# An adaLN block on one core: block maxima written by reductions, eps moved to GpSimd, modulation split in two, and new orders of work on four engines

## The chip, the cores and the metric

The kernel runs on one core of a Trainium2 chip. The metric is the time of one execution in microseconds (us) on the device. The kernel before took 376.43 us, the median of 3 runs (374.93 to 376.72). Below 374.5 us counts as faster and above 378.3 us as slower in what follows, since a change of half a per cent is about what a measurement of this kernel can tell.

## The reference

One transformer block on 8 sequences of 256 tokens with 128 channels: layer norm with a shift and a scale for each sequence, causal attention with 16 heads of 8 channels, a gated residual, and the same again around a mixture of 4 open experts (hidden size 704) of which each token takes two.

```python
mod = (_silu(L0_c) @ L0_wmod).reshape(L0_c.shape[0], 6, 1, -1)
sa, ca, ga, sb, cb, gb = (mod[:, 0], mod[:, 1], mod[:, 2], mod[:, 3], mod[:, 4], mod[:, 5])
ga = (2 * (ga >= 0) - 1) * jnp.maximum(jnp.abs(ga), 0.25)      # gb likewise
h = _layernorm(x, axis=-1) * (1 + ca) + sa
x = x + ga * _L0_attn_ref(h, L0_attn_Wqvk, L0_attn_Wo)         # causal softmax(q k / sqrt(128)) v, then Wo
h = _layernorm(x, axis=-1) * (1 + cb) + sb
x = x + gb * _L0_ffn_ref(h, ...)   # w2 (silu(h w1) * (h w3)), weighted by the top 2 of the gate's softmax
```

## The kernel before

Every engine runs a list of named steps written out by hand in the table `ORDER`, one text per engine; a word such as `mx.0.4` is a step (kind, sequence or pair, part), and a word of TensorE's list also names the PSUM bank that the result goes to (`pk.0.0@0`). An engine executes its list strictly in order, and each step first waits on semaphores: for its input, and on TensorE also for the bank to have been read (`free`). So the order of the work is set by these texts alone, and any step that waits holds up all that stands behind it on its engine.

There are three stages.

1. Setup, to about 15 us. Inputs arrive by DMA. GpSimd (POOL) writes constants in three parts (`const.0`, `const.1`, `const.2`, lines 465 to 502): identity, causal mask, the zeroed tile `peak`, and selectors for the gates and the expert shares. VectorE (DVE) takes the moments of the first tokens (`st1.0`, `moments`, lines 955 to 965) and adds eps to the variance (`veps`, L965); POOL raises it to the power -1/2 (`rs1`, L520). The modulation is six small products (`md`, L744 and L746), copied out by `mde` (lines 1054 to 1059).
2. Attention. For each sequence b: normalise on POOL (`xn1`), transpose (`xnT`), modulate on ScalarE (`hT`), cut into a high and a low part (`hThi` on ACT, `hTlo` on POOL), products to q and k (`qk`), spread over strips (`sp`, evacuated by `ev`), scores `sc` (L806 and L811), block maxima on DVE (`mx`, L1090), the maxima written into column 24 of each strip of `peak` (`mxc`, L1103 and L1104), transposed (`pk`, L823) and added to the q rows (`qm`, L1110), scores again (`ex`, L834) and exponentiated by ACT (`px`, L641), masked by POOL (`mk`, L534), weighted with v (`wg`, L850 and L854), transposed back (`bk`), divided (`bke`), `aT`, `wo`, residual `x1`. Then the second norm: `st2`, `rs2` (L539), `xn2`, `h2T`, `h2e`.
3. Experts, for pairs p of sequences: logits `lg` (L892), the choice on DVE (`rt1`, `rt2`, lines 985 to 1009) with an exponential on ACT between them (`rte`, L662), shares transposed (`sh`, L902); then for 22 units n the up products `g.p.n` and `u.p.n`, and the down product `d.p.n`, each as three products of 512 columns (lines 704 to 706), with `th`, `gl`, `hd`, `hh` and `hl` between. `g.0.0` needs all 12 weight pieces cut (`wc` on ACT, `wl` on POOL, L456) and both second norms of pair 0. From piece 4 on, SP's load of piece i waits until `wl` has cut piece i-4.

From `g.0.0` on, the attention of sequences 3 to 7 is interleaved with the experts. Ahead of it 45 products called `warm` (L731) multiply a constant and are read by nobody; they are the unread products.

```python
ins = nc.vector.bn_aggr(mv[:, k, i, :], stats[:, k, i % PTILES, :])          # moments, then veps by L965
nc.vector.tensor_copy(peak[:, 0, :, :, MAX_ROW], of_heads[:, :, :, 2])       # mxc, L1103
nc.vector.tensor_tensor(peak[:, 1, :, :, MAX_ROW], of_heads[:, :, :, 0], of_heads[:, :, :, 1],
                        ALU.max).then_inc(peak_ready, 1)                     # mxc, L1104
```

## Time and profile before

| | |
|---|---|
| median of 3 runs | 376.43 us (374.93 to 376.72) |
| the profiled execution | 376.75 us |
| its span, first to last instruction | 375.0 us |
| mean granted TensorE clock | 0.978 |
| TensorE (PE) busy | 343.4 us, 92% |
| its weight loads (PEld) | 252.4 us |
| VectorE (DVE) | 263.1 us, 70% |
| ScalarE (ACT) | 224.6 us, 60% |
| GpSimd (POOL) | 252.8 us, 67% |

The span is the profiled execution less 1.7 us around it. A busy time is the union of an engine's instructions; matmuls overlap, so a busy TensorE isn't one at its peak. In the chain that ended last, 76% of the span is TensorE's, 12% VectorE's, 4% GpSimd's and 3% ScalarE's. A granted clock of 1 is TensorE's upper level of 2.4 GHz, and 0.5 its lower of 1.2 GHz.

### The profile page before, as it was taken

Reading aid. Unit: us, or ns where it says so; the run is one execution under the profiler, and the core shown is the slowest. Engines: PE = TensorE matmul, PEld = TensorE weight load, DVE = VectorE, ACT = ScalarE, POOL = GpSimd, SP = SyncE. Lnnn points to the kernel's source line nnn. Section 1 sums busy time; section 2 is a strip of 40 time slices with the busy share of each in tenths; the row PEclk is TensorE's granted clock in tenths of the full one; section 3 lists DMA queues with packets and bytes.
Section 4 is the critical chain, followed back from the end, with each engine's and each line's share of the span. In section 5 each row is a group of like instructions: output and inputs, shape, how many; then the busy total and the mean of one; then the engine's idle time right before and its main releaser. Section 6 shows DMA issues by size and latency. Waiting matters only on the chain.

```text
span 375.0 us, 7020 instructions
## 1 busy us (share of the span) xinstructions
PE 343.4 (92%) x2523; PEld 252.4 (67%) x2523; DVE 263.1 (70%) x504; ACT 224.6 (60%) x376; POOL 252.8 (67%) x239
## 2 busy tenths in 40 slices
PE   0984989989999999999999999799999999999994
PEld 0663656666676676767767776576776777688782
DVE  5699376667787784887868758756787766765672
ACT  2650658575777548664875586458474665555651
POOL 9997472965579629466684667448685876575972
PEclk9998689999999999999999999999999999999998
DMA  8243020000000000000100000000010000100000
GB/s 248 89 120 104 17 72 3 2 2 2 0 3 0 3 2 0 2 0 2 31 1 2 0 2 2 1 3 3 0 30 0 0 2 1 29 2 0 0 2 28
DMA packets 9353, 7.53 MB, mean 20 GB/s; under 512 B 988, under 2 KB 8168, under 8 KB 9320
## 3 DMA queue, kind: packets, MB, share of 16 engines
q1 hardware_dynamic: 9152, 6.69, 6.1%
q8 instruction: 21, 0.34, 0.4%
q10 hardware_dynamic: 168, 0.40, 0.3%
q14 instruction: 12, 0.10, 0.1%
HBM read 6.04 MB, written 1.05 MB: 19 GB/s over the span
## 4 chain that ended last, share of the span: by engine, by line
PE 76%; DVE 12%; POOL 4%; ACT 3%; issue 3%; POOLq 0%; ACTq 0%; DVEq 0%
PE ps L704 17%; PE ps L705 15%; PE ps L706 15%; PE ps L850 4%; PE ps L834 3%; PE ps L806 3%; DVE blockmax L1090 3%; PE ps L811 3%; PE ps L731 3%; PE ps L823 2%; PE ps L716 2%; PE ps L854 2%; PE ps L864 2%; ACT probs L641 2%; PE ps L909 1%
## 5 line engine op out<-in xcount | busy, mean ns | idle before, releaser
L456 POOL TENSOR_TENSOR hid_lo<-work,hid_hi 128x512 fp32r<-128x512 f32 x88 | 112.7, 1295 | 47.2 <-ACT hid_hi L578 46.8
L1150 DVE SCALAR_TENSOR_TENSOR work<-work,ps 128x512 f32<-128x512 f32 x88 | 59.8, 684 | 36.0 <-ACT work L684 35.8
L578 ACT ACTIVATE hid_hi<-work 128x512 fp32r<-128x512 f32 x88 | 55.5, 632 | 31.9 <-PE ps L706 21.2
L684 ACT ACTIVATE work<-ps 128x512 f32<-128x512 f32 x88 | 52.4, 598 | 31.1 <-PE ps L706 28.0
L1161 DVE TENSOR_TENSOR work<-work,ps 128x512 f32<-128x512 f32 x88 | 59.8, 685 | 13.9 <-POOL work L559 4.3
L1090 DVE TENSOR_REDUCE blockmax<-ps 128x6 f32<-128x768 f32 x64 | 58.2, 950 | 14.8 <-PE ps L811 14.6
L641 ACT ACTIVATE probs<-ps 128x768 f32<-128x768 f32 x64 | 48.9, 811 | 18.7 <-PE ps L834 18.5
L534 POOL TENSOR_SCALAR_AFFINE_SELECT probs<-probs 128x1024 f32<-128x1024 f32 x32 | 35.3, 1104 | 31.7 <-ACT probs L641 31.3
L704 PE MATMUL ps<-h_hi,w_hi 128*128 128x512 f32 x96 | 40.7, 424 | 2.7 <-DVE blockmax L1090 2.2
L704 PE MATMUL ps<-hid_hi,w_hi 128*128 128x512 f32 x88 | 36.9, 420 | 1.4 <-POOL hid_lo L456 1.3
L705 PE MATMUL ps<-h_lo,w_hi 128*128 128x512 f32 x96 | 38.0, 396 | 0.0
L706 PE MATMUL ps<-h_hi,w_lo 128*128 128x512 f32 x96 | 38.0, 396 | 0.0
L705 PE MATMUL ps<-hid_lo,w_hi 128*128 128x512 f32 x88 | 34.8, 396 | 0.0
L706 PE MATMUL ps<-hid_hi,w_lo 128*128 128x512 f32 x88 | 34.8, 395 | 0.0
L704 PE MATMUL ps<-xw_hi,w_hi 128*128 128x512 f32 x80 | 33.8, 422 | 0.4 <-POOL xw_lo L456 0.4
L705 PE MATMUL ps<-xw_lo,w_hi 128*128 128x512 f32 x80 | 31.7, 396 | 0.0
L706 PE MATMUL ps<-xw_hi,w_lo 128*128 128x512 f32 x80 | 31.7, 396 | 0.0
L456 POOL TENSOR_TENSOR xw_lo<-work,xw_hi 128x512 fp32r<-128x512 f32 x16 | 20.7, 1293 | 11.2 <-ACT xw_hi L578 11.2
L578 ACT ACTIVATE oT<-ps 128x512 f32<-128x512 f32 x16 | 9.6, 598 | 28.4 <-PE ps L854 28.4
L461 POOL TENSOR_SCALAR xn<-x_sb,mv,rstd 128x128 f32<-128x128 f32 x30 | 23.8, 800 | 4.0 <-ACT hT L581 3.4
L704 PEld LDWEIGHTS ps<-h_hi,w_hi 128*128 128x128 f32 x96 | 18.0, 188 | 9.5 <-DVE blockmax L1090 2.7
L806 PE MATMUL ps<-causal_bf,ident_bf 128*128 128x256 bf16 x128 | 19.8, 278 | 4.7 <-issue 2.1
(156 smaller groups left out, 661.5 us busy)
## 6 DMA issues: line engine op xcount, KB each, us to landing
work<-in_L_ffn_w_dram SPq DMA_DIRECT2D x8, 320.0 KB, 3.1
work<-in_L_ffn_w_dram SPq DMA_DIRECT2D x4, 352.0 KB, 4.0
out_dram<-x_sb SPq DMA_DIRECT2D x4, 256.0 KB, 2.3
x_sb<-in_L_attn_h_dram SPq DMA_DIRECT2D x1, 768.0 KB, 7.1
oT<-in_L_wmod_dram ACTq DMA_DIRECT2D x1, 384.0 KB, 5.1
x_sb<-in_L_attn_h_dram SPq DMA_DIRECT2D x1, 256.0 KB, 3.0
work<-in_L_ffn_w_dram SPq DMA_DIRECT2D x8, 32.0 KB, 2.9
wqvk_sb<-in_L_attn_Wqvk_dram SPq DMA_DIRECT2D x1, 192.0 KB, 5.0
```

Of the source, the lines that this page charges most:

```text
L456: return nc.gpsimd.tensor_tensor(out, value, hi.bitcast(fp32), ALU.subtract)
L534: nc.gpsimd.affine_select(out=band, in_=band, compare_op=ALU.is_ge, fill=0.0, base=0, pattern=[[0, GROUP], [0, 2], [1, P]], channel_multip ...
L578: return nc.scalar.activation(out, in_, ACT.Copy)
L641: nc.scalar.activation(probs[:, g % 2, 2 * hp:2 * hp + 2, :], heads_of(src)[:, :, P:BANK], ACT.Exp, scale=SCORE_SCALE).then_inc(done, 1)
L684: nc.scalar.activation(ring[:, at % RING, :], src, ACT.Tanh, scale=0.5).then_inc(tanh_done, 1)
L704: nc.tensor.matmul(dst, w_hi, x_hi, start=start, stop=False)
L705: nc.tensor.matmul(dst, w_hi, x_lo, start=False, stop=False)
L706: return nc.tensor.matmul(dst, w_lo, x_hi, start=False, stop=stop)
L806: nc.tensor.matmul(heads[j][:, P:3 * P], ident_bf[:], causal_bf[:].rearrange("p i t -> p (i t)"), start=True, stop=True)
L1090: nc.vector.reduce_max(blockmax[:, 2 * u:2 * u + 2, :], heads_of(src)[:, :, 0:CAUSAL].rearrange("p h (n t) -> p h n t", t=P), AX.X).then_i ...
L1150: nc.vector.scalar_tensor_tensor(out=slot, in0=slot, scalar=1.0, in1=banks_of(("g", p, n)), op0=ALU.add, op1=ALU.mult).then_inc(read[place ...
L1161: nc.vector.tensor_tensor(slot, slot, src, ALU.mult).then_inc(done, 1)
```

## The change

- `mxc` writes both halves of the columns by `reduce_max` over the last axis, in place of a copy and an elementwise maximum.
- VectorE's `moments` ends with the aggregate; eps is added on GpSimd by a new helper, `inverse_root`, with a semaphore between it and the power. Two `then`/`ready` pairs on VectorE go, and one VectorE instruction per call.
- The modulation is two steps: `md` (shift and scale of the first norm) with `mde`, and `me` (the rest) with `mee`; `mod_ready` goes and the readers wait for these. The clamp of gb is a step of its own, `gbc`, ahead of `gac`.
- The constants are four parts: the gate's selector `one_batch` is `const.2`, and the shares' constants are `const.3`.
- The texts of `ORDER` for POOL, ACT, PE and DVE are new; SP's is not. There are 58 unread products in place of 45, all of them still ahead of `g.0.0`.

```diff
     "POOL":
-        "const.0 const.1 const.2 rs1.0 wqklo.0 sel.0 xn1.1 hTlo.0 wl.0 hTlo.1 wl.1 wl.2 rs1.1 xn1.2 rs1.2 xn1.3 "
+        "const.0 const.1 const.2 wqklo.0 rs1.0 const.3 xn1.1 hTlo.0 rs1.1 wl.0 hTlo.1 wl.1 xn1.2 xn1.3 wl.2 hTlo.2 "
...
+            def inverse_root(k, t):
+                roots[0] += 1
+                nc.gpsimd.tensor_scalar(veps[:, k, t], mv[:, k, t, 1], LN_EPS, None, ALU.add).then_inc(veps_ready, 1)
+                pool.wait_ge(veps_ready, roots[0])
+                return nc.gpsimd.tensor_tensor(rstd[:, k, t], veps[:, k, t], minus_half[:, 0:t.stop - t.start], ALU.pow)
...
+            def consts_of_gate():
+                nc.gpsimd.memset(one_batch[:], 0.0).then_inc(pool_const, 1)
+                pool.wait_ge(pool_const, 2)
+                nc.gpsimd.affine_select(out=one_batch[:], in_=one_batch[:], compare_op=ALU.not_equal, fill=1.0, base=0,
+                                        pattern=[[-1, NBATCH], [0, P]], channel_multiplier=1).then_inc(consts, 1)
+
             def consts_of_shares():
-                nc.gpsimd.memset(one_batch[:], 0.0).then_inc(pool_const, 1)
...
-                    for m in range(NMOD):
-                        if m != 2:
-                            nc.tensor.matmul(dst[:, m * NBATCH:(m + 1) * NBATCH], wmod_sb[:, m * D:(m + 1) * D],
-                                             cT[:], start=True, stop=True)
+                    for m in (0, 1):
+                        last = nc.tensor.matmul(dst[:, m * NBATCH:(m + 1) * NBATCH], wmod_sb[:, m * D:(m + 1) * D],
+                                                cT[:], start=True, stop=True)
+                    last.then_inc(done, 1)
+                elif kind == "me":
+                    dst, done = free(*step)
+                    for m in (3, 4, 5):
+                        nc.tensor.matmul(dst[:, m * NBATCH:(m + 1) * NBATCH], wmod_sb[:, m * D:(m + 1) * D],
+                                         cT[:], start=True, stop=True)
                     nc.tensor.matmul(dst[0:NBATCH, P:2 * P], cT[:], wmod_sb[:, 2 * D:3 * D], start=True,
                                      stop=True).then_inc(done, 1)
...
                 for i in range(first, first + n):
-                    ins = nc.vector.bn_aggr(mv[:, k, i, :], stats[:, k, i % PTILES, :])
-                then(ins)
-                ready()
-                t = slice(first, first + n)
-                return nc.vector.tensor_scalar_add(veps[:, k, t], mv[:, k, t, 1], LN_EPS)
+                    ins = nc.vector.bn_aggr(mv[:, k, i, :], stats[:, k, i, :])
+                return ins
...
                     of_heads = blockmax[:].rearrange("p (g j) n -> p g j n", g=GROUPS)[:, 2 * n:2 * n + 2, :, :]
-                    nc.vector.tensor_copy(peak[:, 0, :, :, MAX_ROW], of_heads[:, :, :, 2])
-                    nc.vector.tensor_tensor(peak[:, 1, :, :, MAX_ROW], of_heads[:, :, :, 0], of_heads[:, :, :, 1],
-                                            ALU.max).then_inc(peak_ready, 1)
+                    nc.vector.reduce_max(peak[:, 0, :, :, MAX_ROW], of_heads[:, :, :, 2:3], AX.X)
+                    nc.vector.reduce_max(peak[:, 1, :, :, MAX_ROW], of_heads[:, :, :, 0:2], AX.X
+                                         ).then_inc(peak_ready, 1)
```

The new orders at three places. First VectorE, up to the first `mxc` (the two rows on peak). Before, from the veps of `st1.1`:

```order
L965 TENSOR_SCALAR veps<-mv 128x4
L957 BN_STATS stats<-x_sb 128x6 x4
L961 BN_AGGR mv<-stats 128x2 x4
L965 TENSOR_SCALAR veps<-mv 128x4
L1074 TENSOR_TENSOR wo_gated<-wo_sb,ps 128x512 x2
L957 BN_STATS stats<-x_sb 128x6 x4
L961 BN_AGGR mv<-stats 128x2 x4
L965 TENSOR_SCALAR veps<-mv 128x4
L1086 TENSOR_TENSOR qk_lo<-ps,qk_hi 128x512
L1090 TENSOR_REDUCE blockmax<-ps 128x6 x5
L1103 COPY peak<-blockmax 128x8
L1104 TENSOR_TENSOR peak<-blockmax 128x8
```

and with the change, from `qklo.0` (qk_lo):

```order
L1104 TENSOR_TENSOR qk_lo<-ps,qk_hi 128x512
L973 BN_STATS stats<-x_sb 128x6 x4
L977 BN_AGGR mv<-stats 128x2 x4
L973 BN_STATS stats<-x_sb 128x6 x4
L977 BN_AGGR mv<-stats 128x2 x4
L1092 TENSOR_TENSOR wo_gated<-wo_sb,ps 128x512 x2
L1104 TENSOR_TENSOR qk_lo<-ps,qk_hi 128x512
L1108 TENSOR_REDUCE blockmax<-ps 128x6 x5
L1121 TENSOR_REDUCE peak<-blockmax 128x8
L1122 TENSOR_REDUCE peak<-blockmax 128x8
```

Before, `qklo.0` and `st1.1` stand ahead of these rows, and the moments `st1.2` and `st1.3` on either side of the fold (wo_gated). With the change `st1.1` is ahead of `qklo.0`, the other two stand ahead of the fold, none has a veps, and the columns of peak are two reductions.

Second TensorE, from the last scores `sc.0.3` (L806 and L811) to the first second scores `ex.0.0` (L834). Before:

```order
L806 MATMUL ps<-causal_bf,ident_bf 128x256 x4
L811 MATMUL ps<-qk_rows 128x256 x8
L823 MATMUL ps<-ident,peak 128x128 x4
L731 MATMUL ps<-spread 128x512 x4
L834 MATMUL ps<-qk_rows 128x256 x16
L731 MATMUL ps<-spread 128x512
L823 MATMUL ps<-ident,peak 128x128 x4
```

and with the change, from the last row of the spreading `sp.1` (qk_lo) and `qk.2` (hT) to `ex.0.0`:

```order
L807 MATMUL ps<-qk_lo,spread 128x256 x4
L715 MATMUL ps<-hT_hi,wqk_hi 128x256
L716 MATMUL ps<-hT_lo,wqk_hi 128x256
L717 MATMUL ps<-hT_hi,wqk_lo 128x256
L715 MATMUL ps<-hT_hi,wqk_hi 128x256
L716 MATMUL ps<-hT_lo,wqk_hi 128x256
L717 MATMUL ps<-hT_hi,wqk_lo 128x256
L839 MATMUL ps<-ident,peak 128x128 x4
L822 MATMUL ps<-causal_bf,ident_bf 128x256 x4
L827 MATMUL ps<-qk_rows 128x256 x8
L742 MATMUL ps<-spread 128x512 x5
L850 MATMUL ps<-qk_rows 128x256 x8
```

`sp.1` and `qk.2` have moved ahead of `pk.0.0` (peak), which now stands ahead of `sc.0.3`, and `ex.0.0` is behind five unread products where it was behind four.

Third GpSimd, around the first masks `mk.0.0` and `mk.0.1` (probs; w_lo are the weights' low parts `wl`). Before:

```order
L520 TENSOR_TENSOR rstd<-veps,minus_half 128x4
L456 TENSOR_TENSOR w_lo<-work,w_hi 128x640
L456 TENSOR_TENSOR w_lo<-work,w_hi 128x768
L456 TENSOR_TENSOR w_lo<-work,w_hi 128x640
L534 AFFINE_SELECT probs<-probs 128x4x256 x2
L456 TENSOR_TENSOR w_lo<-work,w_hi 128x768
```

and with the change:

```order
L472 TENSOR_TENSOR rstd<-veps,minus_half 128x4
L457 TENSOR_TENSOR w_lo<-work,w_hi 128x640
L457 TENSOR_TENSOR w_lo<-work,w_hi 128x768
L462 TENSOR_SCALAR xn<-x_sb,mv,rstd 128x128 x2
L457 TENSOR_TENSOR w_lo<-work,w_hi 128x640
L457 TENSOR_TENSOR w_lo<-work,w_hi 128x768
L543 AFFINE_SELECT probs<-probs 128x4x256 x2
```

The masks stand behind four weight pieces and a normalisation (`xn1.4`) now, and behind three pieces before.

## Rows read from the trace of the kernel before

**Rows 1.** The page: its head line, and two lines of its section 2 (40 slices).

```profile
span 375.0 us, 7020 instructions
...
PE   0984989989999999999999999799999999999994
...
PEclk9998689999999999999999999999999999999998
```

**Rows 2.** Timeline, 26 to 41 us (start, length, engine, line, operation, idle before).

```profile
30.97 4.33 DVE L1103 COPY peak<-blockmax 128x8 f32<-128x8 f32 x1
...
30.49 4.79 POOL L456 TENSOR_TENSOR w_lo<-work,w_hi 128x640 fp32r<-128x640 f32 x3
...
35.53 1.09 PE L823 MATMUL ps<-ident,peak 128*128 128x128 f32 x4 [4.20 <-DVE peak L1104]
...
36.27 2.06 PE L731 MATMUL ps<-spread 128*128 128x512 f32 x4
...
38.25 0.80 PE L834 MATMUL ps<-qk_rows 32*128 32x256 f32 x8
```

**Rows 3.** Instructions on the tile peak: minimum, median and longest in ns.

```profile
L1103 DVE COPY peak<-blockmax x16: 163/170/4333, 31.0 to 248.0; 128x8 f32<-128x8 f32 x16
...
L1104 DVE TENSOR_TENSOR peak<-blockmax x16: 159/168/1274, 35.2 to 248.1; 128x8 f32<-128x8 f32 x16
```

**Rows 4.** Timeline of VectorE and GpSimd, 18 to 22 us.

```profile
18.50 3.33 POOL L456 TENSOR_TENSOR w_lo<-work,w_hi 128x640 fp32r<-128x640 f32 x2
...
19.18 0.86 DVE L957 BATCH_NORM_STATS2 stats<-x_sb 128x6 f32<-128x128 f32 x4
...
20.07 0.38 DVE L961 BATCH_NORM_AGGREGATE mv<-stats 128x2 f32<-128x6 f32 x4
...
20.49 1.38 DVE L965 TENSOR_SCALAR veps<-mv 128x4 f32<-128x4 f32 x1
```

**Rows 5.** Instructions of line 992, a reduction with one operand in SBUF.

```profile
L992 DVE TENSOR_REDUCE rank<-above x4: 220/220/221, 93.2 to 280.5; 128x16 f32<-128x64 f32 x4
```

**Rows 6.** Timeline of GpSimd, 10 to 17 us.

```profile
10.80 1.03 POOL L520 TENSOR_TENSOR rstd<-veps,minus_half 128x4 f32<-128x4 f32 x1
...
13.30 1.64 POOL L461 TENSOR_SCALAR xn<-x_sb,mv,rstd 128x128 f32<-128x128 f32 x2
...
15.34 0.73 POOL L456 TENSOR_TENSOR hT_lo<-hT,hT_hi 128x256 fp32r<-128x256 f32 x1 [0.39 <-ACT hT_hi L578]
```

**Rows 7.** Timeline of VectorE and TensorE, 23 to 31 us.

```profile
23.20 1.27 DVE L1074 TENSOR_TENSOR wo_gated<-wo_sb,ps 128x512 f32<-128x512 f32 x2
...
24.57 0.60 PE L806 MATMUL ps<-causal_bf,ident_bf 128*128 128x256 bf16 x4 [1.29 <-issue]
...
26.65 4.40 DVE L1090 TENSOR_REDUCE blockmax<-ps 128x6 f32<-128x768 f32 x5
```

**Rows 8.** Windows: length, each engine's busy us, the granted clock, DMA share, GB/s.

```profile
30.00:40.00 10.00, 4.61 (x32) 3.09 (x32) 8.91 (x10) 0.91 (x2) 5.27 (x4) 0.71 0.36 105
...
40.00:50.00 10.00, 9.38 (x102) 6.54 (x102) 4.20 (x6) 6.97 (x10) 6.17 (x5) 0.78 0.15 42
...
50.00:60.00 10.00, 9.19 (x103) 6.67 (x103) 6.52 (x11) 5.71 (x9) 4.91 (x4) 0.83 0.10 31
```

**Rows 9.** Groups of instructions by line and shape: the unread products.

```profile
L731 PE MATMUL ps<-spread 128*128 128x512 f32 x45 | 18.8, 504 | 0.0
```

**Rows 10.** Timeline of TensorE and ScalarE, 88 to 96 us.

```profile
88.24 1.03 PE L892 MATMUL ps<-gate_wT,h2T 128*128 128x4 f32 x8
...
91.14 0.22 ACT L662 ACTIVATE prob<-lshift 128x16 f32<-128x16 f32 x1
...
92.85 0.64 PE L850 MATMUL ps<-probs,v_ones 128*32 128x256 f32 x8
...
94.77 0.60 PE L902 MATMUL ps<-ident,share_cut 128*8 128x128 f32 x4 [0.42 <-issue]
...
95.13 0.48 PE L704 MATMUL ps<-h_hi,w_hi 128*128 128x512 f32 x1
```

61 lines of the change are left out of this document (32 added, 29 removed), and 209 rows, old and new, of the table ORDER.

## The prediction

> **What bounds the kernel now.** I read the page's slices first. TensorE is busy 90% or more in nearly every slice from the eleventh on, 94 us into the span, and ragged before that [rows 1]. So there are two parts: up to the first expert product `g.0.0`, which starts at 95.13 us [rows 10], the kernel is a chain through several engines with holes on TensorE, and behind it TensorE is all but full. The last product's time is that start plus TensorE's work behind it. The unread products all stand ahead of it in both orders, so the work behind it hardly changes, and the prediction is about how much earlier `g.0.0` starts.
>
> The granted clock comes next: the dips to 0.6 and 0.8 lie in slices four to seven [rows 1]. The windows give 0.71, 0.78 and 0.83 for 30 to 60 us [rows 8]: since the clock has only two levels, that is 5.8 + 4.4 + 3.4 = 13.6 us at 1.2 GHz. Then the timeline around the dip. VectorE's copy into peak takes 4.33 us where its median is 0.17 [rows 2, 3]; it ends at 35.3, exactly when a run of three of GpSimd's weight pieces ends (30.49 + 4.79) [rows 2]. TensorE waited 4.20 us for the result and the clock fell behind that hole [rows 2, 8].
>
> The Trainium skill (SBUF — State Buffer, section "SBUF: two separate sides") says that VectorE and GpSimd lock one port pair against each other, VectorE where it copies in a two-port mode or reads two SBUF operands, and that the one who starts first holds it for its instruction. By that the copy would have waited for the end of one piece at 32.1, some 1.1 us, and the edit would be worth 1 us of direct stall, not 4.2. The row shows a wait to the end of the third piece, and the sum goes by the row.
>
> **The change part by part.**
>
> The columns of peak. 16 copies took 0.17 us each but for one, 16 maxima likewise but for two or three (longest 1.27) [rows 3]. The reductions are of the same few elements. What matters is whether they wait for GpSimd. No row shows this reduction, but one of a larger tile with a single SBUF operand takes 220, 220 and 221 ns in its four instances, whatever GpSimd does [rows 5]; and beside a pair of pieces from 18.50 to 21.83 the statistics (0.86 for four) and aggregates (0.38 for four) run at their pace while veps behind them takes 1.38 and ends with the pieces [rows 4]. So one SBUF operand outside a copy or scalar form doesn't wait. I take the whole stall as gone: 4.33 less 0.17, **-4.2 us**; bounds 0 (reductions wait as well) and -4.2.
>
> VectorE ahead of the first maxima. `st1.1` (0.86 + 0.38 + 1.38 = 2.6 us [rows 4]) moves ahead of `qklo.0`, where VectorE had idle time, and three veps go. The fold ends at 24.47 and only then do the first scores start, at 24.57, since they need its bank; VectorE then does another moment and `qklo.1`, and reaches the first maximum at 26.65 [rows 7]. With 2.6 us less ahead of the fold it could end at 21.9, but the new order has `xnT.2` before the scores, and GpSimd reaches `xn1.2` only after `rs1.1`, two weight pieces and `hTlo.1`: from 16.1, the end of `hTlo.0`, 1.2 + 1.7 + 0.7 + 1.7 + 1.6 lead to 23.0 [rows 4, 6]. Scores start near 23.9, the first maximum near 24.9: **-1.7 us**, bounds 0 and -2.6. ACT's new order also has `ev.0.1` behind `hT.2`, which waits for the same transpose; by 25.6 it is through, ahead of VectorE's need.
>
> The setup. rs1.0 started at 10.80 behind the shares' constants and is now ahead of them, near 7.8, once `wqklo` is done. But those constants stand between it and `xn1.1`, and `hTlo.0` behind that started at 15.34 after 0.39 us of waiting for ACT, and `qk.0` waits for its end at 16.1 [rows 6]. GpSimd has the same work before `hTlo.0` as ever, less one cast and plus one eps. So splitting the modulation and the early root bring **0**; bounds +0.5 and -1.0.
>
> The clock. The 10.2 us at 1.2 GHz after the hole hold TensorE's work of 3.5 + 4.4 = 7.9 us (4.61 up to 40 less 1.1 for the scores `sc.0.3` ahead of the hole, then the first 4.4 us of the next window, full) [rows 8]. Seven of those products are unread, 0.43 us each (2.06 for four with the last one's tail) [rows 2], 3.0 us; the other 4.9 us would take half. **-2.5 us**, if no hole of this size comes up elsewhere; bounds 0 and -4.0 (the second dip of 3.4 us too).
>
> Choice of experts. From `lg.0` at 88.24 to `g.0.0` at 95.13 are 6.9 us, of which the exponential at 91.14 stood behind two exponentials of the attention [rows 10]. ACT's new order has `rte.0` two steps earlier. **-0.8 us**, bounds 0 and -1.5. But `wg.2.1`, which ran in this wait from 92.85 to 94.35 (sh.0 at 94.77 after 0.42 of idle) [rows 10], now stands behind `g.0.0`, where TensorE is full: **+1.5 us**.
>
> Masks. GpSimd now has four pieces and one normalisation ahead of `mk.0.0`, 1.6 us each [rows 2]. Counted through its list from 16 us on, it is free for the masks at about 37; counted through ACT's, the exponentials are done at 35 and 37; **+1.3 us**, bounds 0 and +3. Eps on GpSimd: not shown before. Below, nothing; above, a whole power step with eps in it, 1.03 us [rows 6]. It has few elements and no power: I take 0.2 with its semaphore, twelve times, of which two lie on the chain to `g.0.0`: **+0.4**, bounds 0 and +2. Behind `g.0.0` GpSimd has idle time. SP's loads from the fifth on start later by about 1.4 us, since `rs1.1` is ahead of `wl.0`; ACT cuts them much later, so nothing.
>
> Thirteen more unread products: 45 were busy 18.8 us, 0.42 each with their tails [rows 9]. They stand behind steps that wait for ACT, GpSimd or VectorE. Taken at 0; at most 13 x 0.42 = 5.5 us.
>
> Sum: -4.2 - 1.7 + 0 - 2.5 - 0.8 + 1.5 + 1.3 + 0.4 = -6.0 us. `g.0.0` starts at 95.1 - 7.5 = 87.6, and the profiled execution of 376.75 us comes to 370.7; it is 0.3 above the median of its runs, so 370.4 against 376.43.
>
> What is late next: with the stall gone, TensorE waits in this stage for exponentials, and the waits for VectorE's maxima and for masks take turns.
>
> **The rivals.**
>
> Everything at its better bound: -4.2 - 2.6 - 4.0 - 1.5 - 1.0 + 1.5 = -11.8; half of the difference to my sum gives 367.5. For it: clock 1 through the stage needs no hole of 4 us, and none other is in the timeline. Against it: the new waits.
>
> Only the stall comes back: -4.2, and the rest is eaten by masks, unread products and `wg.2.1`; 376.4 - 4.2 + 1.5 = 373.7.
>
> The reductions wait for GpSimd as the copy did. When the first maxima are ready (30 us) GpSimd has pieces and a normalisation back to back up to 37. The stall stays or grows: -6.0 + 4.2 + 2.5 = +0.7, 377.1, or no change. Against it: rows 5. The Trainium skill (VectorE: DVE Perf Modes, section "The perf-mode tier table") gives tensor_reduce one mode only, with no second port; by that rule too this rival falls.
>
> The chain is bound elsewhere, for instance by new places of `wg` and maxima in the full part: before, `rt2` lay ahead of the scores' maxima there in the same way. If each of pairs 1 and 2 costs TensorE 2 to 3 us more, the gain shrinks to 1 and the time is 375.5: no change.
>
> The slower end: the clock. Place: attention from 24 us to `g.0.0`. With more holes of 1 to 2 us between shorter bursts the chip may hold 1.2 GHz in most of the stage. Price: TensorE is busy over 90% there at either level [rows 8], so 10 us at the lower level cost 2.5 as above and, where TensorE ends last, up to 5. I take 0.35 us for each us at the lower level. Without the clock's own term the gain is 3.5 us, so the kernel is slower than before from 13.6 + 3.5 / 0.35 = 23.6 us at 1.2 GHz on, and by more than half a per cent from 29 us; at 38 us the time is 376.4 - 3.5 + 24.4 x 0.35 = 381.4. For it: the second dip at 51 to 55 us came with no large hole. Against it: 58 products fill holes.
>
> **How the numbers follow.** My forecast (368.5 to 373) 0.45; everything at its better bound (below 368.5) 0.16; only the stall (373 to 374.5) 0.13; the reductions wait 0.05; bound elsewhere 0.10, both mostly no change; the clock 0.08, slower; other stalls from orders 0.03, slower. So faster 0.74, no change 0.14, slower 0.12. The range of 365.5 to 377.2 leaves out 0.06 below and some 0.13 above. The likeliest case's own range is 368.5 to 373.
>
> **What would show it.** Right: both instructions on peak at 0.17 us with no outlier, the first `ex` products between 32.5 and 34.5 us in place of 38.25 (less 4.2 and 1.7, and later by what `sp.1` and `qk.2` take, which stood behind them), `g.0.0` between 86 and 89.5, and from there to the end 281 to 283 us against 279.9 before. The granted clock in 30 to 50 us above 0.9. Wrong: an outlier of a reduction on peak beside a piece of GpSimd's; `hTlo.0` earlier than 14.5; the masks `mk.0` later than 39; or a span behind `g.0.0` of more than 284 us.

## Result: 364.15 us, and what the profile after shows

The changed kernel takes 364.15 us (median of 4 runs, 364.04 to 364.47) where the kernel before took 376.49 on the same chip (4 runs, 374.93 to 376.72): a ratio of 0.969, 95% interval 0.967 to 0.972. That is 12.3 us less, where 6.0 were forecast, and it lies below the range. On two other occasions the changed kernel gave 364.13 and 364.16 us, and ratios of 0.971 (0.967 to 0.975) and 0.972 (0.969 to 0.976).

The profiled execution took 364.47 us. The page of the profile after, its head and the lines that answer to [rows 1]:

```profile
span 362.7 us, 7045 instructions
...
PE   2869889996999999999999999999999999999994
...
PEclk9999999998999999999999999999999999999998
```

The 4 of TensorE in slice four (28 to 37 us before) is a 9, and the clock's dips in slices four to seven are gone. The 7 in slice 26 is gone as well. New are the 6 and the clock's 8 in slice ten. This is one execution: a second trace of the same kernel (f1 below) has 6.8 us at 1.2 GHz from 24.6 us on, and `g.0.0` at 87.9 us.

The columns of peak after, minimum, median and longest in ns, which answer to [rows 3]:

```profile
L1121 DVE TENSOR_REDUCE peak<-blockmax x16: 156/161/168, 28.3 to 237.9; 128x8 f32<-128x8 f32 x16
L1122 DVE TENSOR_REDUCE peak<-blockmax x16: 159/162/165, 28.4 to 237.9; 128x8 f32<-128x16 f32 x16
```

Of the 4333 and 1274 ns nothing is left. The timeline of TensorE after, where [rows 2, 10] were read (start, length, idle before):

```profile
29.27 0.60 PE L839 MATMUL ps<-ident,peak 128*128 128x128 f32 x4
...
32.03 0.51 PE L850 MATMUL ps<-qk_rows 32*128 32x256 f32 x8
...
38.38 0.64 PE L866 MATMUL ps<-probs,v_ones 128*32 128x256 f32 x8 [1.31 <-POOL probs L543]
...
86.69 0.60 PE L918 MATMUL ps<-ident,share_cut 128*8 128x128 f32 x4 [2.29 <-DVE blockmax L1108]
...
87.05 0.58 PE L715 MATMUL ps<-h_hi,w_hi 128*128 128x512 f32 x1
```

`pk.0.0` (L839) starts at 29.27 in place of 35.53, with no 4.20 us of idle time ahead of it, `ex.0.0` (L850) at 32.03 in place of 38.25, and the first expert product `g.0.0` (L715) at 87.05 in place of 95.13: 8.1 us earlier, where I had 7.5. From there to the end are 362.7 - 87.05 = 275.65 us. Before they were 279.9, and I had forecast 281 to 283. **The error lies behind `g.0.0`**: 4.2 us gained where I had 1.5 lost.

Two things are seen there at once. A product of the hidden layer's low part, before and then after (minimum, median, longest in ns):

```profile
L705 PE MATMUL ps<-hid_lo,w_hi x88: 392/397/400, 108.3 to 369.5; 128*128 128x512 f32 x88
```

```profile
L716 PE MATMUL ps<-hid_lo,w_hi x88: 387/389/402, 104.0 to 357.2; 128*128 128x512 f32 x88
```

The same instruction on tiles of the same size is 8 ns shorter at the same granted clock; where one product follows another directly they start 233.9 ns apart on average before and 229.2 after (median 234 and 227; the 627 and 622 distances under 245 ns). And the longest hole of TensorE behind `g.0.0` is gone. Before, around 234 us, VectorE and then TensorE (the three comparisons are `rt2.2`, the choice of experts of the third pair):

```profile
230.32 1.12 DVE L985 TENSOR_TENSOR above<-prob 128x64 f32<-128x64 f32 x1 [0.45 <-ACT prob L662]
231.37 1.34 DVE L986 TENSOR_TENSOR same<-prob 128x64 f32<-128x64 f32 x1
232.74 1.22 DVE L988 TENSOR_TENSOR same<-same,before 128x64 f32<-128x64 f32 x1
...
236.65 0.50 PE L704 MATMUL ps<-h_hi,w_hi 128*128 128x512 f32 x1 [2.24 <-DVE blockmax L1090]
```

After, the same three comparisons and the fourth:

```profile
222.25 1.12 DVE L998 TENSOR_TENSOR above<-prob 128x64 f32<-128x64 f32 x1
223.29 0.21 DVE L999 TENSOR_TENSOR same<-prob 128x64 f32<-128x64 f32 x1
223.54 0.22 DVE L1001 TENSOR_TENSOR same<-same,before 128x64 f32<-128x64 f32 x1
223.80 0.22 DVE L1003 TENSOR_TENSOR above<-above,same 128x64 f32<-128x64 f32 x1
```

Only one of them waits, and no idle time of TensorE hangs on it. So three theories stood for what I had missed: the place of the tiles in memory (the change turns `stats` from two halves of four entries into 16, moves `minus_half` behind `rstd`, and so shifts everything behind), the orders behind `g.0.0`, and the rest of the code.

### The profile page after: what moved, and what is told of

It reads as the page before. It is cut to its first block, busy times and chain, and to the rows that moved or that the text cites. A ratio compares the mean times of both kernels' runs of the same rounds, so it can differ in the third digit from the quotient of the medians.

```text
span 362.7 us, 7045 instructions
## 1 busy us (share of the span) xinstructions
PE 337.8 (93%) x2536; PEld 249.8 (69%) x2536; DVE 249.0 (69%) x492; ACT 222.6 (61%) x376; POOL 255.9 (71%) x251
## 4 chain that ended last, share of the span: by engine, by line
PE 77%; POOL 9%; DVE 7%; issue 2%; ACT 2%; DMA 1%; POOLq 0%; SPq 0%; DVEq 0%; ACTq 0%
PE ps L715 17%; PE ps L717 15%; PE ps L716 15%; PE ps L866 4%; PE ps L850 3%; PE ps L822 3%; PE ps L827 3%; POOL w_lo L457 3%; PE ps L742 2%; PE ps L727 2%; PE ps L870 2%; PE ps L880 2%; POOL xn L462 2%; PE ps L925 2%; PE ps L839 2%
## 5 line engine op out<-in xcount | busy, mean ns | idle before, releaser
L715 PE MATMUL ps<-h_hi,w_hi 128*128 128x512 f32 x96 | 39.5, 412 | 0.0
L715 PE MATMUL ps<-hid_hi,w_hi 128*128 128x512 f32 x88 | 37.4, 425 | 1.4 <-POOL hid_lo L457 1.4
L715 PE MATMUL ps<-xw_hi,w_hi 128*128 128x512 f32 x80 | 33.8, 422 | 1.0 <-POOL xw_lo L457 0.4
L866 PE MATMUL ps<-probs,v_ones 128*32 128x256 f32 x256 | 21.0, 400 | 1.9 <-POOL probs L543 1.3
L715 PEld LDWEIGHTS ps<-hid_hi,w_hi 128*128 128x128 f32 x88 | 16.5, 188 | 8.4 <-POOL hid_lo L457 4.5
L639 ACT ACTIVATE qk_rows<-ps,minus_row 128x1024 fp32r<-128x1024 f32 x16 | 17.4, 1116 | 7.2 <-PE ps L807 7.2
```

What stands on the lines that cost most here:

```text
L715: nc.tensor.matmul(dst, w_hi, x_hi, start=start, stop=False)
L866: nc.tensor.matmul(dst[j * STRIP:(j + 1) * STRIP, m * SEQ:(m + 1) * SEQ], v_ones[:, 0, g * GROUP + j, :], probs[:, g % 2, j, P:CAUSAL], st ...
```

## The experiments

Four groups of four kernels (e, f, g, h), each group on one chip beside the kernel before. "g.0.0" is its start in the profiled run, "behind" is the span less that; "half" is the time at the lower clock, in us, between 80 and 100 us. Other stretches at the lower clock lie outside that window and are named where they matter. The places of tiles in memory are worked out from the order and the sizes of the tiles in the kernels; no trace shows an address.

| run | median us (range) | ratio to before (95%) | g.0.0 | behind | half |
|---|---|---|---|---|---|
| e1_before_layout | 374.32 (372.4-376.1) | 0.996 (0.993-0.998) | 91.8 | 279.4 | 0 |
| e2_before_reduce | 369.14 (368.4-369.6) | 0.981 (0.978-0.985) | 86.6 | 280.1 | 0 |
| e3_after_old_orders | 365.74 (364.5-367.4) | 0.973 (0.968-0.978) | 85.9 | 278.2 | 0 |
| e4_after_copy | 366.46 (365.7-367.4) | 0.975 (0.971-0.978) | 89.6 | 276.1 | 3.4 |
| f1_after_again | 364.13 (363.6-366.5) | 0.971 (0.967-0.975) | 87.9 | 274.0 | 0 |
| f2_after_weights_32 | 366.98 (365.9-368.4) | 0.979 (0.975-0.983) | 86.9 | 277.2 | 3.4 |
| f3_after_inputs_64 | 365.16 (364.8-367.3) | 0.974 (0.970-0.978) | 87.1 | 276.2 | 3.4 |
| f4_after_no_unread | 369.81 (368.4-371.9) | 0.986 (0.980-0.991) | 90.5 | 276.1 | 10.4 |
| g1_after_wg_first | 363.85 (363.7-364.7) | 0.971 (0.966-0.976) | 88.7 | 273.5 | 3.4 |
| g2_after_eps_vector | 365.86 (365.3-369.3) | 0.978 (0.972-0.984) | 87.5 | 276.6 | 3.4 |
| g3_after_45_unread | 364.97 (363.4-365.1) | 0.974 (0.968-0.979) | 87.7 | 274.0 | 0 |
| g4_after_attn_64 | 364.12 (363.8-365.0) | 0.972 (0.967-0.977) | 88.3 | 275.0 | 3.4 |
| h1_old_front_new_back | 361.95 (360.9-362.4) | 0.965 (0.962-0.968) | 85.9 | 273.5 | 0 |
| h2_after_again | 364.16 (363.9-366.7) | 0.972 (0.969-0.976) | 87.0 | 275.4 | 3.4 |
| h3_old_orders_again | 366.81 (365.6-367.3) | 0.978 (0.975-0.981) | 86.8 | 278.4 | 0 |
| h4_eps_vector_again | 365.77 (365.1-368.1) | 0.976 (0.972-0.979) | 89.7 | 276.6 | 3.4 |

**e1.** The kernel before with the new places in memory alone:

```diff
-        minus_half = sb("minus_half", [P, PTILES])
...
-        stats = sb("stats", [P, 2, PTILES, 6])
+        stats = sb("stats", [P, 2, NBATCH * TILES, 6])
...
+        minus_half = sb("minus_half", [P, PTILES])
```

> The kernel before with one edit: the tile of minus one half is declared where the changed kernel declares it, and the tile of the statistics has the changed kernel's size, so that every large tile stands where it does there (the weights 32 bytes lower, all from the transposed activations on 576 bytes higher). Theory 1 (place in memory): the 792 expert products follow each other at 229 ns in place of 234, and the time falls by 3.5 to 4 us to about 372.6; the holes and the low clock from 34 us stay. Theory 2 (new orders alone make the rate) and theory 3 (it is the chip or the execution, not the kernel): 376.4, within 0.5 us, products at 234 ns or at whatever the kernel before has on this chip.

Measured: the low part's product in e1's trace:

```profile
L705 PE MATMUL ps<-hid_lo,w_hi x88: 387/389/628, 105.0 to 365.6; 128*128 128x512 f32 x88
```

389 ns with not one instruction changed: the pace of the products goes with the place. But the part behind `g.0.0` fell only by 0.5 us (279.9 to 279.4), and the time by 0.9 us, 0.4% (interval 0.2 to 0.7%). The 0.5 is a difference of two things. The 628 in the row above is a product at 1.2 GHz: e1's trace has a stretch of 3.4 us at that clock from 233.25 us on, at the end of the hole that the choice of experts of the third pair leaves (2.29 us there). The trace before has the same hole and no such stretch. The windows of 4 us behind the hole, before and then e1:

```profile
236.00:240.00 4.00, 3.31 (x21) 2.23 (x21) 4.00 (x9) 1.12 (x2) 1.15 (x1) 1.00 0.00 0
```

```profile
233.00:237.00 4.00, 4.00 (x13) 3.21 (x13) 3.18 (x7) 1.12 (x2) 1.31 (x2) 0.57 0.00 0
```

Both traces run the same products in the same order, so they can be laid beside each other instruction by instruction: the first 20 behind the hole take 3.2 us before and 4.5 in e1. That stretch costs 1.3 us, and over the rest of the part the new place gains 1.9. The same stretch is in the traces of e2, e3 and h3, the other runs with the old orders, at 1.2 to 1.3 us each.

The start of `g.0.0` at 91.8 in place of 95.1 is put down to other things than the place: the copy took 1.37 us in this execution and the maximum behind it 1.84, where before the copy alone took 4.33, and of the clock's stretches at 1.2 GHz the one at this stall lasts 6.8 us in place of 10.2. So the stall in [rows 2] was a long instance of something that changes from one execution to the next.

**e2.** The reductions alone, in the kernel before:

```diff
-                    nc.vector.tensor_copy(peak[:, 0, :, :, MAX_ROW], of_heads[:, :, :, 2])
-                    nc.vector.tensor_tensor(peak[:, 1, :, :, MAX_ROW], of_heads[:, :, :, 0], of_heads[:, :, :, 1],
-                                            ALU.max).then_inc(peak_ready, 1)
+                    nc.vector.reduce_max(peak[:, 0, :, :, MAX_ROW], of_heads[:, :, :, 2:3], AX.X)
+                    nc.vector.reduce_max(peak[:, 1, :, :, MAX_ROW], of_heads[:, :, :, 0:2], AX.X
+                                         ).then_inc(peak_ready, 1)
```

> The kernel before with the columns of peak written by two reductions, nothing else. Theory 1 (the copy's wait for GpSimd is the stall): both instructions at 0.16 us everywhere, the hole of 4.2 us on TensorE at 31 us goes, the clock stays at its upper level from there to 50 us, and the first expert product starts 5 to 7 us earlier: 370.5. Rival (TensorE would have waited for something else just behind, and the low clock comes anyway): 373 to 375. Rival (reductions wait for GpSimd too): 376.4.

Measured: 6.1 us less than before on its chip, half of the whole gain. `pk.0.0` starts at 31.8, the clock is 1.00 from 30 us up to `g.0.0`, and `g.0.0` starts at 86.6, 8.5 us earlier than in the trace before and 5.2 earlier than in e1's. These are my two terms of the columns and the clock, 4.2 + 2.5 = 6.7. Behind `g.0.0` there are 280.1 us for 279.9, which is again a difference of two things: the stretch at 1.2 GHz behind the third pair's hole costs 1.2 us, and the reductions gain 0.9 us at a place that I had not counted. Before, a maximum of the columns waits there as well, and TensorE for it:

```profile
141.05 1.25 DVE L1104 TENSOR_TENSOR peak<-blockmax 128x8 f32<-128x8 f32 x1
...
142.45 0.63 PE L823 MATMUL ps<-ident,peak 128*128 128x128 f32 x4 [0.78 <-DVE peak L1104]
```

**e3.** All of the changed kernel but its orders, which are those of before (45 unread products).

```diff
-        "const.0 const.1 const.2 wqklo.0 rs1.0 const.3 xn1.1 hTlo.0 rs1.1 wl.0 hTlo.1 wl.1 xn1.2 xn1.3 wl.2 hTlo.2 "
+        "const.0 const.1 const.2 const.3 rs1.0 wqklo.0 sel.0 xn1.1 hTlo.0 wl.0 hTlo.1 wl.1 wl.2 rs1.1 xn1.2 rs1.2 xn1.3 "
...
```

> The changed kernel's code with the orders of the kernel before: reductions, eps on GpSimd, modulation in two steps and its layout of memory, but each new step stands right behind the one it was cut from, the constants stand in a row, and there are 45 unread products. If the reductions and the place in memory carry the gain: 376.4 - 5.5 - 3.8 = about 367, and the new orders are worth 3 us. If the new orders carry it: 371 or more. Eps on GpSimd behind VectorE's aggregate costs 0.23 us and a hand-over of some 0.1 for each, hidden behind the first expert product.

Measured: 365.74, only 1.6 us over the changed kernel, with `g.0.0` 1.2 us earlier than in the changed kernel's first profile and 2.5 us more behind it. The orders win behind `g.0.0` and lose ahead of it. The same kernel gave 366.81 later (h3), so about 1 us between two medians of one kernel is no difference.

**e4.** The changed kernel with the copy and the maximum back in the columns (e2's edit, reversed).

> The changed kernel with the copy and the elementwise maximum back in place of the two reductions. In its order GpSimd has weight pieces and a normalisation back to back when the first maxima are ready at 28.3 us, up to the masks at about 36. Theory 1: the copy waits there for 3 to 7 us, TensorE's hole and a stretch at the lower clock come back, and the time is 368 to 372. Rival (the new order has cover): 364 to 365.5.

Measured: 366.46, 2.3 us more. Copy and maximum in e4's trace:

```profile
L1121 DVE COPY peak<-blockmax x16: 164/218/1022, 28.2 to 240.9; 128x8 f32<-128x8 f32 x16
L1122 DVE TENSOR_TENSOR peak<-blockmax x16: 159/165/1858, 29.1 to 241.1; 128x8 f32<-128x8 f32 x16
```

Both wait, up to 1.0 and 1.9 us. The time lies between the two expectations. A hole comes back on TensorE, of 1.43 us ahead of `pk.0.1` at 35.97 us, and a stretch of 3.4 us at 1.2 GHz from 36.06 us on. The reductions are worth 6.1 us in the old orders and 2.3 in the new ones (366.46 against 364.16 in h2; the intervals overlap): the gains of the edits don't add. It is not that GpSimd leaves the copies room: it works without a break from 25.5 to 37.9 us there. The first copy ended with one weight piece, after 0.94 us, where in [rows 2] it lasted through three; why is not shown.

**f1 and f2.** f1 is the changed kernel again. f2 moves one tile that takes 32 bytes ahead of the expert weights:

```diff
+        minus_half = sb("minus_half", [P, PTILES])
         w1_hi = sb("w1_hi", [P, UNITS, P], fp32r)
...
-        minus_half = sb("minus_half", [P, PTILES])
         xn1 = sb("xn1", [P, 2, TILES, D])
```

> The changed kernel again, as the measure for the three runs beside it. Every theory expects what it gave before: a ratio to the kernel before of 0.967 to 0.973, first expert product near 87 us, about 275.6 us from there to the end, expert products 227 ns apart in the middle and 229 in the mean.

> The changed kernel with one 32-byte tile put ahead of the six expert weight tiles in place of behind them, so that these start at 32 past a multiple of 64 bytes as in the kernel before, and the tiles that the products read beside them stay where the change has put them. Theory A (the place of the weight tiles sets how fast the expert products follow each other): 234 ns apart in place of 229 in the mean, 792 products, so up to 3.6 us longer; what other engines take of it leaves 2 to 3.6, time 366 to 368, ratio to the unchanged new kernel 1.006 to 1.010. Theory B (it is the place of the other operand, which the change moved by 64 bytes): 229 ns apart, no change of time. Theory C (no place matters, the orders make the difference): 229 ns apart, no change.

**f3.** 64 bytes of room ahead of the tokens' tiles:

```diff
+        room = sb("room", [P, 16])
         h2T = sb("h2T", [P, NBATCH * SEQ])
```

> The changed kernel with 64 bytes of room ahead of h2T, so that the split tokens, the weighted tokens and the hidden values start at 64 past a multiple of 128 bytes, as in the kernel before, and the weights stay. Theory A (weights): products 229 ns apart, no change. Theory B (the other operand): 234 ns apart, 2 to 3.6 us longer. Theory C: no change.

Measured, the low part's product in f2 and then in f3:

```profile
L716 PE MATMUL ps<-hid_lo,w_hi x88: 392/395/403, 103.8 to 358.6; 128*128 128x512 f32 x88
```

```profile
L717 PE MATMUL ps<-hid_lo,w_hi x88: 387/392/398, 104.0 to 357.7; 128*128 128x512 f32 x88
```

f2: starts 233.0 ns apart on average for 228.9 in f1, which theory A wants for the weights. The time is 2.9 us longer, though the two intervals overlap at their ends. In the profile, compared with traces that have the same half-clock stretch (275.65 and 275.4 behind), it is 1.6 to 1.8 us. f3: 230.3 ns apart, a third of f2's step, and 1.0 us longer, which the intervals don't tell from none. So A holds, B with a smaller price at most, and C is out.

**f4.** One unread product in place of 58:

```diff
-        "gw.0@0 cT.0@1 md.0@7 me.0@6 warm.0@0 warm.1@0 warm.2@0 xnT.0@7 warm.3@0 warm.4@0 v.0@0 warm.5@1 warm.6@1 "
+        "gw.0@0 cT.0@1 md.0@7 me.0@6 warm.0@0 xnT.0@7 v.0@0 "
...
```

> The changed kernel with 1 in place of 58 unread products; what it computes is the same. My term for the 13 more unread products was zero. Theory D (the unread products keep the clock up; the clock stayed at 1.00 up to 87 us with them): without them stretches at half clock come back between 10 and 60 us, as before at 30 to 60 us (0.71, 0.78, 0.83), each half-clock stretch of some 4 us costing about 2: first expert product 3 to 8 us later, ratio to the new kernel 1.008 to 1.022. Rival E (the clock stays up because the holes of TensorE are gone, and the unread products only fill time it would wait in anyway): clock 1.00 and the first expert product within 1 us of 87, or earlier since the engine is free sooner.

Measured: 5.7 us longer. Windows of f4 (time, busy of PE, PEld, DVE, ACT and POOL, then clock, share of DMA and GB/s):

```profile
30.00:40.00 10.00, 8.02 (x74) 4.91 (x76) 6.59 (x11) 6.88 (x10) 10.00 (x9) 0.69 0.51 146
40.00:50.00 10.00, 7.32 (x108) 4.80 (x104) 5.80 (x11) 5.83 (x8) 7.09 (x7) 0.84 0.12 33
...
80.00:90.00 10.00, 6.75 (x64) 4.19 (x57) 8.03 (x20) 4.00 (x7) 3.14 (x4) 0.75 0.00 0
90.00:100.00 10.00, 9.58 (x85) 6.33 (x84) 5.25 (x10) 5.66 (x10) 2.61 (x3) 0.73 0.01 2
```

The lower clock is back in six of the ten windows up to 100 us, 85 to 95 us without a break, so in the first expert products too. `g.0.0` is 2.5 us later than in f1 and the part behind it 2.1 longer. Theory D holds: the intervals of f4 and f1 (0.980 to 0.991 and 0.967 to 0.975) lie apart.

**g1.** `wg.2.1` goes into the hole of 2.29 us, and its eviction ahead of `she.0` on ScalarE:

```diff
-        "sc.3.2@02 sc.3.3@46 sh.0@0 g.0.0@1 wg.2.1@2 bc.0.0@0 ex.3.0@35 v.3@7 bk.2@1 pk.3.1@0 xnT.5@3 sp.4@46 u.0.0@1 "
+        "sc.3.2@02 wg.2.1@4 sh.0@0 sc.3.3@46 g.0.0@1 bc.0.0@0 ex.3.0@35 v.3@7 bk.2@1 pk.3.1@0 xnT.5@3 sp.4@46 u.0.0@1 "
```

> The changed kernel with the probabilities' product wg.2.1 put ahead of sh.0 and of sc.3.3 (its result in bank 4) and its eviction ahead of she.0 on ScalarE. In the changed kernel TensorE stands still for 2.29 us ahead of sh.0, behind the two stalled comparisons of the choice of experts (1.12 and 1.06 us), and wg.2.1 (2.15 us with its gap) follows g.0.0. Theory A (the hole is worth what it lasts, and the half clock that followed it in two of three traces goes with it): g.0.0 about where it was (87 to 88.5, sc.3.3 and wg.2.1 now lie ahead of it), the part behind it 2 to 4 us shorter, time 361 to 363, ratio to the new kernel 0.990 to 0.996. Rival B (block maxima of sc.3.3 come later on VectorE, and what is saved is given back at peaks and gates of the next block): within 0.5% of the new kernel or slower.

Measured: 363.85, no difference. The hole ahead of `sh.0` is gone, but the block maxima of `sc.3.3` come later and TensorE waits in their place, at `ex.3.0`:

```profile
86.96 0.83 PE L918 MATMUL ps<-ident,share_cut 128*8 128x128 f32 x4
...
90.90 0.51 PE L850 MATMUL ps<-qk_rows 32*128 32x256 f32 x8 [0.99 <-DVE blockmax L1108]
```

Nor did the lower clock go with the hole: g1's trace has the stretch of 3.4 us as well, from 84.06 us on, so that `wg.2.1` itself ran in it:

```profile
84.24 1.08 PE L866 MATMUL ps<-probs,v_ones 128*32 128x256 f32 x8 [0.92 <-POOL probs L543]
```

These eight products take 0.64 us at the upper clock (f1). Rival B holds: VectorE is what is late there, and a fuller TensorE doesn't make it faster. What closing the hole is worth where the clock stays up is not shown.

**g2.** Eps on VectorE, as before:

```diff
-                nc.gpsimd.tensor_scalar(veps[:, k, t], mv[:, k, t, 1], LN_EPS, None, ALU.add).then_inc(veps_ready, 1)
-                pool.wait_ge(veps_ready, roots[0])
...
-                return ins
+                then(ins)
+                ready()
+                t = slice(first, first + n)
+                return nc.vector.tensor_scalar_add(veps[:, k, t], mv[:, k, t, 1], LN_EPS)
```

> The changed kernel with eps added on VectorE again, as before (one instruction and one wait more on VectorE for each of 4 + 8 sets, one fewer of 0.23 us on GpSimd, each). My term was +0.4 us for eps on GpSimd. Theory A (the prediction's): without it 0.4 us shorter or the same, 363.5 to 364.5. Rival B (VectorE was the engine that the first maxima wait for, so taking its instruction away was a gain): with it back the first peak 0.3 to 0.8 us later and the time 0.3 to 1.5 us longer.

Measured: 365.86, some 1.7 us over f1 and h2, with a wide interval; it was repeated as h4.

**g3.** 45 unread products:

```diff
-        "gw.0@0 cT.0@1 md.0@7 me.0@6 warm.0@0 warm.1@0 warm.2@0 xnT.0@7 warm.3@0 warm.4@0 v.0@0 warm.5@1 warm.6@1 "
+        "gw.0@0 cT.0@1 md.0@7 me.0@6 warm.0@0 warm.1@0 xnT.0@7 warm.2@0 warm.3@0 v.0@0 warm.4@1 "
...
```

> The changed kernel with 45 in place of 58 unread products, every fourth or fifth left out, so as many as the kernel before has. With one alone it took 5.7 us longer (369.8 for 364.1) and its clock fell to 0.69 to 0.95 in six stretches of ten ahead of 100 us. My term for the 13 more was zero. Theory A (the worth goes with the number): 13 of 57 times 5.7 us, so 1.3 us longer. Theory B (45 are enough; a clock that holds is what counts): no change, within 0.5 us. Theory C (which gaps are filled decides, not how many): more than 2 us longer.

Measured: 364.97, which can't be told from the 364.1 to 364.2 of the changed kernel. Theory C is out; A's 1.3 us is neither shown nor excluded.

**g4.** The attention's tiles at multiples of 64 bytes:

```diff
+        lmax = sb("lmax", [P, PTILES])
         xn1 = sb("xn1", [P, 2, TILES, D])
...
-        lmax = sb("lmax", [P, PTILES])
```

> The changed kernel with the 32-byte tile lmax put ahead of xn1, so that the attention's tiles (hT, qk_rows, v_ones, peak, probs, oT, attn) start at a multiple of 64 bytes and not 32 past one; weights and tokens of the experts stay. With the six weight tiles 32 past a multiple of 64 the expert products were 4 ns slower each, about 1.8%. Theory A (the place matters for what TensorE loads or streams wherever it is): products of attention 1 to 3% shorter, the expert products the same, time 0.3 to 1 us less. Theory B (it matters only where one long product follows another without a gap): no change in time.

Measured: 364.12, nothing changed, and the expert products stay at 229.1 ns apart. Rival B.

**h1 and h3, with h2 beside them.** h1 has the old orders up to the first expert product and the new ones behind it, h3 the old ones all through (e3 again), h2 is the changed kernel. From h3 to h1, TensorE:

```diff
-        "wg.2.1@5 sh.0@6 g.0.0@7 v.3@0 bc.0.0@5 bk.2@1 xnT.5@6 pk.3.1@0 ex.3.0@35 aT.2@7 u.0.0@1 g.0.1@0 u.0.1@7 "
+        "warm.42@5 warm.43@5 warm.44@5 wg.2.1@5 sh.0@6 g.0.0@7 bc.0.0@0 ex.3.0@35 v.3@7 bk.2@1 pk.3.1@0 xnT.5@3 "
...
```

> The changed kernel's code with the old orders up to the first expert product (cut on each engine at the choice of experts of the first pair, 45 unread products) and the new orders behind it. With old orders all through, g.0.0 came at 85.9 us and the end 274.8 us behind it; with new orders all through 87.1 to 87.9 and 270.6 (272.3 where a half-clock stretch fell behind g.0.0). Theory A (the gain behind g.0.0 is the order there): g.0.0 at 86 and 270 to 271 us from there, in all 1.0 to 2.0 us less than the new kernel, 362.0 to 363.1, and 3 to 4 us less than the old orders all through. Rival B (the new front hands work on in a better state, and its back alone gains little): 273 to 275 us behind g.0.0, no better than the new kernel.

> The changed kernel again, on the chip of the other three: 363.5 to 365, 0.97 of the kernel before, by every theory.

> The changed kernel's code with the old orders all through, again: 1.3 to 2.0 us longer than the new kernel by theory A (4.2 us lost behind g.0.0, 1.2 to 2 won ahead of it and the clock in between); rival B the same.

Measured: h1 has 273.5 us behind `g.0.0` and h3 278.4, the same code behind the same front; the times are 361.95 and 366.81. (The expectation counts to the end of TensorE's last product: by that h1 has 270.0 us, where theory A had 270 to 271.) **The orders behind `g.0.0` are worth 4.9 us** by the profiles, and 4.9 by the times, or 3.8 if e3 stands for the old orders. Theory A holds. h1 against h2 is the front: the new one loses 2.2 us. h3's trace has the hole of before again, 2.17 us, and shows what each comparison waits for:

```profile
220.43 1.11 POOL L542 TENSOR_SCALAR_AFFINE_SELECT probs<-probs 128x1024 f32<-128x1024 f32 x1 [1.16 <-ACT probs L649]
220.49 1.12 DVE L997 TENSOR_TENSOR above<-prob 128x64 f32<-128x64 f32 x1 [0.33 <-ACT prob L672]
...
221.51 1.29 POOL L456 TENSOR_TENSOR hid_lo<-work,hid_hi 128x512 fp32r<-128x512 f32 x1
221.54 1.34 DVE L998 TENSOR_TENSOR same<-prob 128x64 f32<-128x64 f32 x1
...
222.75 1.29 POOL L456 TENSOR_TENSOR xw_lo<-work,xw_hi 128x512 fp32r<-128x512 f32 x1
222.91 1.22 DVE L1000 TENSOR_TENSOR same<-same,before 128x64 f32<-128x64 f32 x1
...
226.82 0.79 PE L714 MATMUL ps<-h_hi,w_hi 128*128 128x512 f32 x1 [2.17 <-DVE blockmax L1107]
```

Each of the three comparisons ends within 0.1 us of a GpSimd instruction that it ran beside, three times in a row; by its elements it needs 0.22. Behind them stand the block maxima, and for these TensorE waits. In h1 and in the changed kernel one comparison in this place waits, not three. Counted over all steps behind `g.0.0`, TensorE's idle time is 7.0 us in h3 and 4.6 in h1. The time from the start of each of the 792 expert products to the start of what follows it, holes included, is 200.0 us in h3 and 196.2 in h1, for `pk` 4.8 and 3.4.

A second part is the clock. h3's stretch at 1.2 GHz begins at 226.86 us, at the end of the hole, and h1 has neither. The product behind the first one, before and then in h3:

```profile
236.98 0.40 PE L705 MATMUL ps<-h_lo,w_hi 128*128 128x512 f32 x1
```

```profile
227.41 0.63 PE L715 MATMUL ps<-h_lo,w_hi 128*128 128x512 f32 x1
```

Laid beside the trace before, which has the hole alone, it costs h3 1.3 us. So of the 4.9 us the hole is 2.2 and the stretch behind it 1.3.

**h4.** The kernel of g2 again.

> The changed kernel with eps on VectorE, again beside the changed kernel. By my term 0.4 us shorter; by what the first run showed 1 to 2 us longer, most of it behind g.0.0, where the statistics of the second half's blocks share VectorE with gates and maxima.

Measured: 365.77, against 364.16 for h2, ratio to before 0.976 (0.972 to 0.979) against 0.972 (0.969 to 0.976). Twice 1.6 to 1.7 us, though the intervals overlap. Eps on VectorE in g2's trace, then on GpSimd in the changed kernel's:

```profile
L979 DVE TENSOR_SCALAR veps<-mv x12: 169/500/1069, 4.8 to 261.9; 128x2 f32<-128x2 f32 x8, 128x4 f32<-128x4 f32 x4
```

```profile
L470 POOL TENSOR_SCALAR veps<-mv x12: 224/236/257, 7.0 to 261.5; 128x2 f32<-128x2 f32 x8, 128x4 f32<-128x4 f32 x4
```

**The version that beats both** is h1, at 0.965 (0.962 to 0.968) of the kernel before and 2.2 us under the changed one. In its trace the clock is 1.00 in every window up to 100 us.

## Why the prediction was right and wrong, step by step

**Columns of peak, and the clock (-4.2 and -2.5): right.** Together 6.7 us; alone in the kernel before the reductions gave 6.1 (e2). The clock of 30 to 50 us is 1.00, as the mark above 0.9 wanted. One detail was read wrongly: the clock fell inside the hole, at 34.2 us, and not behind it; and the second dip, which I had in the bound only, is gone as well. My price for the slower end called TensorE over 90% busy at either level, but the first window of [rows 8] has 4.61 us of 10. The Trainium skill's rule (SBUF — State Buffer, section "SBUF: two separate sides"), by which I would have taken 1 us of stall, says that the one who starts first holds the shared ports for one instruction. The traces show both: comparisons that end with one GpSimd instruction each (h3), and a copy that lasted through three [rows 2]. Nor was the size of the stall a fixed one: 4.33 us in one execution, 1.37 and 1.84 in another of the same instructions (e1), where each of the two ended with one weight piece. In the new orders the same edit is worth 2.3 (e4).

**VectorE ahead of the first maxima (-1.7): direction right, too small by 1 us.** After:

```profile
23.88 4.52 DVE L1108 TENSOR_REDUCE blockmax<-ps 128x6 f32<-128x768 f32 x5 [1.43 <-PE ps L827]
```

The first maximum starts at 23.88 in place of 26.65, 2.8 us earlier, just past my bound of 2.6; the scores start at 22.81, before my 23.9. `pk.0.0` is then 6.3 us earlier and `ex.0.0` 6.2, where I had 5.9; 32.03 is just below the mark of 32.5.

**Setup (0): too little.** `hTlo.0` starts at 14.75 for 15.34, above the mark of 14.5, and `qk.0` at 15.57 for 16.57: 1.0 us, the bound that I gave.

**Choice of experts (-0.8): wrong sign.** From `lg.0` (78.51) to `g.0.0` are 8.5 us, before 6.9 with `wg.2.1` in between. `rte.0` is earlier, but the comparisons of `rt2.0` stand beside GpSimd's masks and two of them take 1.12 and 1.06 us for 0.2, and the block maximum that frees `sh.0`'s bank stands behind them. Moving `wg.2.1` behind `g.0.0` cost what I had: TensorE has eleven `wg` steps behind `g.0.0` for ten, 16.2 us for 14.8 (f1 against g1), 1.4 us. **The good agreement of `g.0.0` (8.1 us earlier for 7.5) is luck in part:** up to `lg.0` the kernel gained 9.7 us (78.51 for 88.24) where my terms give 6.7, and from there to `g.0.0` it lost 1.7 where I had a gain of 0.8. The first 3.0 are the 1.0 of the maxima and, by my own bound, some 1.5 of the second dip of the clock; the rest is not placed.

**Masks (+1.3):** the first mask starts at 35.95, my count through GpSimd's list gave 37, and TensorE waits 1.31 us for it. **Thirteen more unread products (0):** not told from zero (g3). That the term was right hides that the 57 together hold 5.7 us (f4).

**Eps on GpSimd (+0.4): wrong sign.** It is a gain of 1.6 to 1.7 us in the new orders (g2, h4; the intervals overlap), 1.0 to 1.2 of it behind `g.0.0` (276.6 for 275.4 and 275.65). I priced what it adds on GpSimd, which is right (0.24 us each), and not what it takes off VectorE: twelve instructions of 169 ns that took 393 in the median and up to 1379, which I put down to waits for GpSimd like the copy's. The edit also moves a pair of semaphore steps off VectorE, and no run parts the two. I had read such a wait in [rows 4] (1.38) and used it for the first maxima alone.

**The step that failed** is in the first paragraph: "The unread products all stand ahead of it in both orders, so the work behind it hardly changes". The work does not, but the pace of a product, TensorE's holes and the clock are no part of it. The prediction put the part behind at 281.4 us, and it measured 275.65. Laid beside each other instruction by instruction, the traces place the change from 279.9 us like this.

- The code with the old orders takes 278.2 and 278.4 (e3, h3), **-1.6**. In that, the reductions are -0.9 (e2, the maximum at 141 us), the place of the tiles -1.9 (e1), and a stretch at 1.2 GHz behind the third pair's hole, which the trace before has not, +1.3. What is left for eps and the rest of the code in the old orders is 0.2 or less.
- The new orders, in both halves, take it to 274.0 (f1), **-4.3**, in which the +1.4 of `wg.2.1` is counted. The hole of 2.2 and the stretch of 1.3 go with them.
- The half-clock stretch behind the hole of 2.29 us, which the changed kernel's first trace has and f1's has not, adds **+1.4 to +1.7**.

The place is worth about the same in both orders: 1.9 us in e1 and 1.6 in f2, outside the stretches. The medians (0.9 and 2.9) seem to say otherwise, but their intervals hold either. It is less than the 4 to 5 ns on each of the 792 products, 3 to 4 us; that the rest goes into longer waits is argued, and no run shows it by itself. Every one of these sizes is read from one trace for each kernel.

My rival "bound elsewhere" named the right place and the wrong sign: it said that `rt2` lay "ahead of the scores' maxima there in the same way" in both orders. In the old order three comparisons of pair 2 met three GpSimd instructions, and in the new one a single comparison did. The rival "everything at its better bound" (-11.8) is the nearest in number, but not in its reasons: its bounds are all ahead of `g.0.0`, which moved by 8.1.

The new front is worse than the old by 2.2 us in the medians and by 2.9 to 3.0 in the traces of h1 and h2, since h1's profiled execution is 0.9 under its median. The traces place 1.0 ahead of `g.0.0` and 1.9 behind it: the choice of experts takes 8.5 us for 6.9 from `lg.0` on, `wg.2.1` is still to do, and the half-clock stretch follows. Closing the hole alone gives nothing back (g1). What stays open is why a product is slower with its weights 32 past a multiple of 64 bytes, why the same hole is followed by a stretch at 1.2 GHz in one execution and not in another, and what the last 1.4 us of the 4.9 of the orders behind `g.0.0` are.

## What to carry to other kernels

A part in which an engine is busy nine tenths is not one whose length is fixed: list its holes by what ended them, and where a change rewrites the orders or the list of tiles, price both for that part too. Count an instruction that leaves an engine by the time it takes in the trace, waits included, and not only by what it costs on the engine that it moves to. And where two halves of an order can be cut at one point, time the combinations: here the old front and the new back are 2.2 us better than the new whole (the new front with the old back was not timed). Before two traces are compared by one total, lay them beside each other where the order is the same: a total of 0.5 us was a gain of 1.9 and a stretch of the lower clock of 1.3.
